# A mixer's VectorE steps beside a ring of gathers: moved from round 36 to rounds 22 to 43 and spread thinner

### Which function is being tuned?

```python
xn = _layernorm(x, axis=-1)
x = x + _L0_gnn_ref(xn, src, dst, ...) + _L0_mix_ref(xn[None], ...)[0]
x = x + _L0_ffn_ref(_layernorm(x, axis=-1)[None], ...)[0]
xn = _layernorm(x, axis=-1)
x = x + _L1_gnn_ref(xn, src, dst, edge_type_8, ...) + _L1_mix_ref(xn[None], ...)[0]
x = x + _L1_ffn_ref(xn_of_x, ...)[0]
# _L0_gnn: e = relu((xn[dst]-xn[src]) @ theta.T + xn[src] @ phi.T + b); segment_max(e, dst)
# _L1_gnn: segment_sum(h_all[src, edge_type], dst) + xn @ loop_w + bias, gelu, layernorm
# _L0_mix: kv = k2n.T @ v over all nodes;  (v + q2n @ kv / sqrt(N)) @ W_out + b_out
# _L1_mix: context = softmax(k over nodes).T @ v per head;  (q @ context) @ W_out + b_out
```

### What does the change do?

The copies of the sums out of PSUM are taken after round 21 (layer 0) and round 23 (layer 1). What depends on TensorE's answer is done two rounds, or one and two more rounds, of folds later, and the copies and sums that depend on nothing go ahead of it. The loop over the five groups starts at round 28 and 30 and has three rounds per group in layer 0 (one addition in six steps, then one in three), two in layer 1 (one in six steps). No operation is added or taken away.

```diff
-BESIDE = 36
+MID0, BESIDE0 = 22, 28
+MID1, BESIDE1 = 24, 30
@@ gather0_mix0, vector
-            with v.Fori(12, BESIDE) as i:
+            with v.Fori(12, MID0) as i:
                 gather_fold(nc, K, v, L, i, RING, False)
             v.wait_ge(kv_done, 1)
             nc.vector.tensor_copy(kvT.rearrange("p k n -> p (k n)"), PS[:, 5, :]).then_inc(kv_copied, 1)
             nc.vector.tensor_copy(K.nrm[:, 0:2], PS[:, 6, 0:2]).then_inc(kv_copied, 1)
+            for k in range(DK):
+                own.link(nc.vector.tensor_copy(wE[:, k, 0:D], K.wtheta[:, k, :]))
+            with v.Fori(MID0, MID0 + 2) as i:
+                gather_fold(nc, K, v, L, i, RING, False)
             v.wait_ge(norm_root, 1)
...
-                own.link(nc.vector.tensor_copy(wE[:, k, 0:D], K.wtheta[:, k, :]))
...
             v.sem_inc(end_weights, 1)
             v.sem_inc(p1_free, GRP)
+            with v.Fori(MID0 + 2, BESIDE0) as i:
+                gather_fold(nc, K, v, L, i, RING, False)
 
             with v.Fori(0, NG) as g:
-                def constant_part(s):
-                    u, X = s // 3, K.X[:P]
-                    if s % 3 == 0 and u < GRP:
+                def parts(s):
+                    X = K.X[:P]
+                    if s % 6 == 0 and 1 <= s // 6 <= GRP:
+                        u = s // 6 - 1
                         t = g * GRP + u
                         v.wait_ge(ae_psum, t + 1)
...
-                def attention_part(s):
-                    u, X = s // 3, K.X[:P]
-                    if s % 3 == 0 and u < GRP:
+                    if s % 3 == 0 and s > RING * 2:
+                        u = (s - RING * 2 - 1) // 3
                         t = g * GRP + u
                         v.wait_ge(p1_psum, t + 1)
                         v.wait_ge(mix_added, t + 1)
...
-                gather_fold(nc, K, v, L, g * 2 + BESIDE, RING, False, constant_part)
-                gather_fold(nc, K, v, L, g * 2 + BESIDE + 1, RING, False, attention_part)
-            with v.Fori(BESIDE + 2 * NG, ROUNDS) as i:
+                for r in range(3):
+                    gather_fold(nc, K, v, L, g * 3 + r + BESIDE0, RING, False, lambda s, r=r: parts(r * RING + s))
+            with v.Fori(BESIDE0 + 3 * NG, ROUNDS) as i:
@@ gather1_mix1, vector
-            with v.Fori(12, BESIDE) as i:
+            with v.Fori(12, MID1) as i:
...
-            v.wait_ge(ctxT_psum, 1)
-            nc.vector.tensor_copy(ctxT, PS[:, 5, 0:128]).then_inc(ctxT_ready, 1)
-            v.wait_ge(w_psum, 1)
-            link(nc.vector.tensor_scalar(Wmix, PS[:, 6, 0:D], kfac, None, ALU.mult))
...
-            v.sem_inc(end_weights, 1)
+            gather_fold(nc, K, v, L, MID1, RING, False)
+            v.wait_ge(ctxT_psum, 1)
+            nc.vector.tensor_copy(ctxT, PS[:, 5, 0:128]).then_inc(ctxT_ready, 1)
+            with v.Fori(MID1 + 1, MID1 + 3) as i:
+                gather_fold(nc, K, v, L, i, RING, False)
+            v.wait_ge(w_psum, 1)
+            nc.vector.tensor_scalar(Wmix, PS[:, 6, 0:D], kfac, None, ALU.mult).then_inc(end_weights, 1)
+            with v.Fori(MID1 + 3, BESIDE1) as i:
+                gather_fold(nc, K, v, L, i, RING, False)
...
-                    if s % 3 == 0 and u < GRP:
+                    if s % 6 == 5:
+                        u = s // 6
...
-                gather_fold(nc, K, v, L, g + BESIDE, RING, False, mix_part)
-            with v.Fori(BESIDE + NG, ROUNDS) as i:
+                for r in range(2):
+                    gather_fold(nc, K, v, L, g * 2 + r + BESIDE1, RING, False, lambda s, r=r: parts(r * RING + s))
+            with v.Fori(BESIDE1 + 2 * NG, ROUNDS) as i:
```

More of the change, by code:

```diff
@@ L1385, in _, with parts @@
             link(nc.vector.tensor_tensor(row1[:, D:2 * D], row1[:, D:2 * D], beta_row, ALU.add))
-            v.sem_inc(end_weights, 1)
+            gather_fold(nc, K, v, L, MID1, RING, False)
[7 more added lines that the diff above has]
+                gather_fold(nc, K, v, L, i, RING, False)
             with v.Fori(0, NG) as g:
-                def mix_part(s):
-                    u, X = s // 3, K.X[:P]
-                    if s % 3 == 0 and u < GRP:
+                def parts(s):
+                    X = K.X[:P]
+                    if s % 6 == 5:
+                        u = s // 6
                         t = g * GRP + u
```

### Where does the old version spend its time?

The page is one execution under the profiler, slowest core; times in us unless marked ns, Lnnn a source line. Parts: engine busy times, 40 slices in busy tenths (PEclk is TensorE's granted clock), DMA queues, the critical chain, the costliest instruction groups (busy, mean ns, idle before and its releaser), DMA issues. The chain is left out here.

```text
span 3120.6 us, 29867 instructions
## 1 busy us (share of the span) xinstructions
PE 1178.1 (38%) x4890; PEld 801.2 (26%) x4891; DVE 1264.1 (41%) x2768; ACT 467.2 (15%) x1463; POOL 1761.6 (56%) x1821
## 2 busy tenths in 40 slices
PE   4570890000554006988982011000008300042994
PEld 3120560000222005973451001000004100042994
DVE  7533433333444355551223343333334433550223
ACT  3230110000111003532221011000001000321441
POOL 3777777777677751000027777777776776325331
PEclk9685555555677557998996555555556555555997
DMA  7666665666566641009456666566665655232225
GB/s 237 209 206 204 212 209 201 213 212 208 174 212 207 202 132 38 0 0 192 145 166 207 202 211 209 201 213 212 210 204 183 209 204 194 58 135 81 70 70 152
DMA packets 182444, 530.92 MB, mean 170 GB/s; under 512 B 70387, under 2 KB 88063, under 8 KB 153293
## 3 DMA queue, kind: packets, MB, share of 16 engines
q1 hardware_dynamic: 90258, 284.94, 26.0%
q0 software_dynamic: 92144, 245.53, 26.0%
HBM read 264.20 MB, written 266.05 MB: 170 GB/s over the span
## 5 line engine op out<-in xcount | busy, mean ns | idle before, releaser
L357 POOL DMA_INDIRECT G<-htab,index_sb x808 | 774.0, 958 | 662.8 <-DMA index_sb<-index 406.3
L357 POOL DMA_INDIRECT G<-btab,index_sb x808 | 773.8, 958 | 270.7 <-issue 244.4
L370 DVE SCALAR_TENSOR_TENSOR G<-G,keep 128x256 f32<-128x256 f32 x808 | 392.3, 486 | 594.3 <-DMA G<-htab,index_sb 548.5
L370 DVE SCALAR_TENSOR_TENSOR G<-G,pen 128x256 f32<-128x256 f32 x808 | 392.2, 485 | 591.8 <-DMA G<-btab,index_sb 546.5
L1183 PE MATMUL PS<-arena,xTs 128*125 128x512 f32 x400 | 178.5, 602 | 14.7 <-ACT arena L1155 14.7
L1336 PE MATMUL PS<-ident,arena 128*128 128x128 f32 x1 | 0.5, 477 | 452.8 <-DVE arena L1371 452.8
L1592 POOL DMA_INDIRECT node_ys<-ys,XT x56 | 68.7, 1226 | 150.3 <-DVE ys L1830 150.3
L612 PE MATMUL PS<-arena 128*128 128x256 f32 x8 | 3.7, 635 | 334.8 <-DVE nrm L667 334.8
L1336 PEld LDWEIGHTS PS<-ident,arena 128*128 128x128 f32 x1 | 0.2, 183 | 453.0 <-DVE arena L1371 453.0
L387 PE MATMUL PS<-ident,G 128*128 128x128 f32 x4 | 1.3, 434 | 298.8 <-DVE G L370 298.8
L1697 PE MATMUL PS<-xTs,G 128*128 128x128 f32 x896 | 110.7, 278 | 0.1
(11 more groups left out here) (355 smaller groups left out, 2225.0 us busy)
## 6 DMA issues: line engine op xcount, KB each, us to landing
hist<-G SPq DMA_DIRECT2D x202, 1024.0 KB
htab<-arena SPq DMA_DIRECT2D x25, 896.0 KB
G<-btab,index_sb POOLq DMA_INDIRECT x808, 2.9
G<-htab,index_sb POOLq DMA_INDIRECT x808, 2.9
arena<-in_ffn_W_dram SPq DMA_DIRECT2D x2, 4096.0 KB
slots<-ys SPq DMA_DIRECT2D x4, 1799.0 KB, 34.8
XT<-slots SPq DMA_DIRECT2D x56, 128.5 KB, 2.1
arena<-node_ys SPq DMA_DIRECT2D x10, 560.0 KB
```

The costliest lines, as they stand in the source:

```text
L357: nc.gpsimd.indirect_dma_start(K.G[:, s, :], None, L.table, bass.IndirectOffsetOnAxis(ap=K.index_sb[:, s:s + 1], axis=0)).then_inc(K.lande ...
L370: nc.vector.scalar_tensor_tensor(K.G[:, s, :], K.G[:, (s - 1) % RING, :], L.factor[:, bass.ds(i * RING + s, 1)], K.G[:, s, :], L.op0, L.op ...
```

### What were the times without the change?

| what | value |
| --- | --- |
| median of three runs (lowest to highest) | 3124.47 us (3116.13 to 3127.57) |
| the profiled execution, its span | 3122.42 us, 3120.6 us |
| GpSimd busy; VectorE busy | 1761.6 us; 1264.1 us |
| L357, the gathers, 808 in each layer | mean 958 ns each |
| L370, the folds, 808 in each layer | mean 485 and 486 ns each |
| first and last fold of layer 0; of layer 1 | 82.3 and 1111.2 us; 1614.0 and 2642.7 us |
| layer 0, start of L666 and of L677 | 806.79 us and 814.42 us |
| layer 0, one tile's two additions (L687, L695) | mean 415 and 478 ns |
| layer 1, TensorE at L1336 waited for VectorE's L1371 | 452.8 us, until 2339.08 us |

### What was predicted before the run?

GpSimd's gathers were taken to set the pace. Savings of 11.7 us in layer 0, 8.6 us in layer 1 and about 1 us of a longer pause, less 1 us, made 20 us off 3124.5: 3104 us, range 3098 to 3113.

### What happened to the run time?

New time over old: 0.9941, so faster.

The kernel takes 3104.46 us after the change (median of six, 3101.84 to 3106.63) against 3124.43 us before (six, 3116.13 to 3127.57): 20.0 us less. The ratio is 0.9941 with a 95% interval of 0.9928 to 0.9954. The interval stands for 14.4 to 22.5 us. The profiled execution of after has a span of 3104.8 us, 15.8 us under that of before; it was the slowest of after's six.

The account below looks back on a forecast made before the run.

Parts of the forecast that it names:

- What sets the pace: GpSimd's gathers start 1.25 us apart, 0.95 us of it busy; whatever GpSimd loses there is lost to the end.
- The main cause: At the mixer's block, VectorE waits for TensorE, half rings are stored late and GpSimd stalls: 12.3 us, 9.8 us in layer 1.
- The early place: Fetching at rounds 22 and 24 is late enough: sums lay ready 334.8 us before the fetch, 452.8 us in layer 1.
- The sum: Both layers' stalls and a later pause, less 1 us for remaining delays: 20 us off 3124.5, or 3104 us.
- 11.7 us for layer 0: GpSimd's stalls beside layer 0's mixer, 12.3 us, less 0.6 us for the usual 0.30 us twice.
- 8.6 us for layer 1: GpSimd's four waits at layer 1's mixer block, 9.8 us, less 1.2 us of usual pauses.
- longer pause: A pause following the waits in layer 1, expected to go as well: about 1 us gained.
- The deduction of 1 us: Taken off the gain for pieces of mixer work that still delay a store: 1 us.
- a piece of up to 3 us at a round's start: Each piece left of the mixer's block takes at most about 3 us of VectorE at a round's start.
- an addition of 0.4 to 0.5 us in three to six steps: Beside the folds, each addition fits into the 0.75 us that a step leaves VectorE free.
- The danger named: Additions over 25 rounds instead of 15 each delay a half ring 0.7 us: 35 us lost, 3139 us; chance slower 0.03.
- the block and the first tiles: After round 35 VectorE leaves the folds, then waits for TensorE at each first tile; GpSimd stalls 2.43 and 9.90 us.

### Why was the prediction right?

**What sets the pace.** It was said that GpSimd's gathers, 1.25 us apart, set the pace of both stages, and that a stall of GpSimd is lost for good. The runs bear this out in the large. With only the block moved to an earlier round and nothing else, GpSimd's stalls of 2.34 and 9.83 us in layer 0 stayed and the kernel took 3126.67 us against 3123.09 us. With the block taken apart but left late it took 3106.12 us, and GpSimd's waits for folds fell from 24.9 us (ten) to 4.1 us (six). They don't show it microsecond by microsecond: the kernel with the block moved had 4.1 us less of waits in its profile and a median 3.6 us higher.

The Trainium skill, "DMA: Bandwidth & Descriptors", section "SWDGE vs HWDGE vs iDMA", says that for a transfer issued from GpSimd a core of that engine computes the descriptors in software. The trace fits this, as GpSimd is busy for 958 ns at each gather; what it does in them no run here shows.

**The main cause.** The block of mixer work and the first tiles after it made VectorE wait for TensorE between two folds, so half rings were folded and stored late and GpSimd had to wait for them: 24.9 us in the launch before, 2.8 us after. Less the usual 0.30 us for each of the six waits that are gone, that is 24.9 - 2.8 - 1.8 = 20.3 us, and the medians show 20.0 us. VectorE's own waits of the kernel before in layer 0, 780 to 1080 us, show the tiles' part:

```profile
DVE X L687 <- PE PS L622: 11.0, 5, 6.0
```

In the changed kernel VectorE waits for none of them.

What removed the stalls is that TensorE has its answer ready when VectorE comes for it. Two edits do that. Asking TensorE some rounds ahead was enough nearly by itself: with the block taken apart, late and with the loop left dense, the kernel took 3106.12 us. Thinning the loop was enough for most of it: with the block in one piece it took 3107.47 us. The changed kernel has both, at 3104.46 us, and the intervals of the three overlap. The early place has no part in it that the runs show.

**The sum.** It was 11.7 us for layer 0, 8.6 us for layer 1 and about 1 us for a longer pause there, less 1 us for pieces that would still delay a store: 20 us and 3104 us. The measured time is 3104.46 us. The stall of layer 0 went as counted. The deduction of 1 us was not needed, since no such delay is left in layer 0 and only 0.3 us in layer 1. The terms of layer 1 are those of one execution. The longer pause was this gather of the kernel before, 1.7 us over the usual:

```profile
2375.73 0.94 POOL L357 DMA_INDIRECT G<-htab,index_sb  x1 [1.96 <-issue]
```

In the kernel with the change in layer 0 alone, layer 1 is the same code as before. No such pause is there (the longest is 0.6 us), and the waits for folds of layer 1 are 6.2 us instead of 10.1 us. That the total came out to within 1 us is therefore partly luck: the gain is known to 14.4 to 22.5 us, and a sum from another execution could have been some 4 us less. The pair of profiles doesn't settle it, as the gathers of after were 7.1 us slower in all, and what lies outside the gathers varies by some microseconds too.

**The split between the layers.** The change in layer 0 alone brought 8.7 us (5.3 to 12.2), where 11.7 us had been counted; the interval holds both. Of the whole gain of 20.0 us that leaves about 8 to 15 us for layer 1, where 9.6 us had been counted. The split is less certain than the total: the ten times of that kernel fall into two groups some 5 us apart, with the median between them, and GpSimd's waits for folds in layer 1 were 10.1 us in one execution and 6.2 us in another of the same code.

**Why no new stall came.** It was argued that a piece of up to 3 us at a round's start, and an addition of 0.4 to 0.5 us in three to six steps, fit into VectorE's free time. The first piece took 1.8 us in layer 0 and the second 3.8 us, from 570.70 to 574.54 us, and GpSimd's next gathers still began after pauses of 0.30 us. The danger named was that each of the thinly spread additions would hold up a store by 0.7 us; GpSimd waited for no fold beside them in layer 0, and once, for its usual 0.30 us, in layer 1. The dense loop was hardly a danger either once TensorE had been asked ahead: with an addition in three steps the kernel took 3106.12 us, and one gather of layer 1 waited 1.0 us, as VectorE there still waited 9.3 us for TensorE's tiles.

**What the prediction left undivided.** It named the block and the first tiles together. Keeping the block in one piece and thinning the loop alone gave 3107.47 us: 2.46 us of the block's stall stayed, and the stall of 9.90 us fell to 1.39 us. VectorE waited for the first tile alone, 1.3 us, where it had waited for five, 11.0 us. Most of the gain can thus be had without taking the block apart: 15.6 us by the medians, 9.7 to 20 us by that kernel's interval.

### What carries over to other kernels?

Where one engine folds a ring for another and does side work in between, look for the first use of another engine's answer after it was asked for: there a short wait is multiplied, as here at all five tiles of the first group. Ask, go on with the main loop for a round or two, and then fetch; where in the loop this happens matters little if the answer is there. What a change of this kind is worth can be read before it is made, as the pacing engine's waits on the ring beside the side work, less its usual pause. One profile gives it to a few microseconds only: the same code stalled 10.1 us in one execution and 6.2 us in another.

### What had not been expected

The stall of layer 1 was longer where TensorE's clock rose later. In the kernel before TensorE was busy almost without a break from 2343 us on, and yet the granted clock stayed at the level of 1.2 GHz for 24 us. With the change in layer 0 alone, same code in layer 1, it rose after 10 us. What set the moment is not shown. Windows of the kernel before, then of that one (stretch, its length, busy time and instructions of TensorE, its weight loads, VectorE, ScalarE and GpSimd, granted clock, DMA share, GB/s):

```profile
2343.00:2367.00 24.00, 23.85 (x40) 11.53 (x40) 7.62 (x17) 1.49 (x4) 12.59 (x14) 0.50 0.38 121
2367.00:2382.00 15.00, 14.30 (x44) 6.96 (x42) 7.93 (x18) 4.46 (x15) 10.21 (x11) 0.98 0.62 219
```

```profile
2339.00:2349.00 10.00, 9.57 (x16) 4.61 (x16) 2.41 (x6) 0.37 (x1) 7.74 (x8) 0.50 0.44 129
2349.00:2372.00 23.00, 21.77 (x67) 11.04 (x66) 12.23 (x28) 5.20 (x17) 13.41 (x14) 0.99 0.51 172
```

At the low level a tile took 4.85 us from one addition to the next, at the high one 2.54 us, as four additions of the kernel before show:

```profile
2348.22 0.42 DVE L1394 TENSOR_TENSOR X<-X,PS 125x256 f32 x1 [4.32 <-PE PS L1349]
...
2353.07 0.42 DVE L1394 TENSOR_TENSOR X<-X,PS 125x256 f32 x1 [2.79 <-PE PS L1349]
...
2370.89 0.42 DVE L1394 TENSOR_TENSOR X<-X,PS 125x256 f32 x1 [0.59 <-PE PS L1349]
...
2373.43 0.42 DVE L1394 TENSOR_TENSOR X<-X,PS 125x256 f32 x1 [0.49 <-PE PS L1349]
```

VectorE chased five tiles at the low level in the first case and two in the second, and GpSimd's longest stall was 7.76 us and 5.63 us (first the kernel before, then the other):

```profile
2363.98 1.03 POOL L357 DMA_INDIRECT G<-htab,index_sb  x1 [7.76 <-DVE G L370]
```

```profile
2358.49 0.94 POOL L357 DMA_INDIRECT G<-htab,index_sb  x1 [5.63 <-DVE G L370]
```

With the mixer's block only moved to an earlier round, in one piece, the clock rose after 10 us as well and the stall was 5.82 us. In the changed kernel's one profile no stall of layer 1 is left to depend on the clock. VectorE waits for no tile there, though the first tiles ran at the low level too.

The Trainium skill, "TensorE: Matmul & The Clock Gate", Part 1, has the two levels of 1.2 and 2.4 GHz, set by how busy TensorE has been. The traces agree on the levels, with 0.50 and 0.98 to 0.99 granted; busy time by the profile does not tell the two executions apart, as TensorE was busy 23.85 of 24.00 us in one and 9.57 of 10.00 us in the other at the low level. The same part of that page of the Trainium skill says that the point of the change varies from run to run, by about half a microsecond either way. That it varies the traces show, but by far more, 24 and 10 us after the start of the same work, and here the measurement decides.

The time that GpSimd takes to start a gather differed between the six profiles by as much as a small stall. All 808 starts of layer 0 together took 773.8 us before and 777.8 us after. They took 776.6 us with the block only moved, 773.9 us with it taken apart late, 773.1 us with the loop alone made thinner, and 776.3 us with the change in layer 0 alone, which has the same layer 0 as the whole change.

Part of this is chance. The 352 starts of rounds 0 to 21, ahead of every edit, took 336.4 to 339.0 us over the six; they account for 1.5 of the 4.0 us between before (337.5) and after (339.0). The next 224 starts, rounds 22 to 35, took 213.8 us before and 216.2 us after, the other 2.4 us. There the kernels with mixer work in these rounds took 215.1 to 216.2 us, those without it 213.8 and 214.7 us. In layer 1 the same rounds give no such order: with the change in layer 0 alone, and so no mixer work in them, they took 215.2 us. Whether part of the 2.4 us belongs to the change stays open.
